# Row sums of the probabilities by accumulating DMA, three of four key tiles split, and rings of seven chunks and five tiles

## The diff under test

The running sum of a unit's probabilities moves from GpSimd's additions to DMAs: the first chunk is copied to `at_sums` from the sync queue, and the other three are added to it by accumulating DMAs that GpSimd issues, two halves to a chunk. GpSimd folds the four tiles into one a step after the unit's end. Three key tiles of four are split now (twelve of sixteen); their parts lie in a ring of five tiles, split in pieces of two and one (or one, one and one where the ring wraps). The probabilities lie in a ring of seven chunks. The row sums and both output halves of a unit move to one later step, the query projection moves ahead of the scores of the unit's last chunk, and the last unit's sums are turned on TensorE and don't go through DRAM.

```diff
-    STEPS = U * CH + 9
-
-    PAIRED = (2, 2, 2, 2)
-
-    PAIR_AT = (0, max(PAIRED[0::2]))
-    PAIR_ROOM = PAIR_AT[1] + max(PAIRED[1::2])
-    split_at = {kt: n for n, kt in enumerate(kt for kt in range(KT) if kt % KPC < PAIRED[kt // KPC])}
+    LAST_OUT = (U + 1) * CH + 3
+    STEPS = LAST_OUT + 2
+
+    CHUNK_RING, PAIRED, PAIR_RING = 7, 3, 5
+
+    def pieces(n):
+
+        at = PAIRED * n % PAIR_RING
+        return ((0, 2), (2, 1)) if at + 2 <= PAIR_RING else ((0, 1), (1, 1), (2, 1))
+
+    def pair_slots(n, t, count):
+        at = (PAIRED * n + t) % PAIR_RING
+        return slice(at, at + count)
+
+    split_at = {kt: n for n, kt in enumerate(kt for kt in range(KT) if kt % KPC < PAIRED)}
...
+    def outputs(u, c):
+
+        if u == U + 1 and c < 2:
+            return (c,)
+        return (0, 1) if c == 1 and 3 <= u <= U else ()
...
-            p_hi, p_lo = (sb(f"at_p_{part}", [P, PAIR_ROOM, BT], F32R) for part in ("hi", "lo"))
-            prob = [sb(f"at_prob{j}", [P, KT, BT]) for j in range(2)]
+            p_hi, p_lo = (sb(f"at_p_{part}", [P, PAIR_RING, BT], F32R) for part in ("hi", "lo"))
+            prob = sb("at_prob", [P, CHUNK_RING, KPC, BT])
...
-            acc2 = sb("at_acc2", [P, 2, BT])
+            ones = top[:, 0, 0:P]
+            sums = sb("at_sums", [P, KPC, BT])
...
+            def wait_sums(eng, u, c, half):
+                if c == 0:
+                    eng.wait_ge(sums_begun[half], 16 * (u + 1))
+                else:
+                    eng.wait_ge(sums_added[half], 16 * (u * (CH - 1) + c))
...
             def pair(u, c, half):
-                return prob[u % 2][:, c * KPC + 2 * half:c * KPC + 2 * half + 2, :]
+                return prob[:, (u * CH + c) % CHUNK_RING, 2 * half:2 * half + 2, :]
...
+                    def begin_sums(u):
+                        for half in range(2):
+                            sp.wait_ge(exp_done, 2 * u * CH + half + 1)
+                            if u >= 1:
+                                sp.wait_ge(folded, 2 * u - 1 + half)
+                            sp.dma_start(sums_half(half), pair(u, 0, half)).then_inc(sums_begun[half], 16)
...
+                        u, c = divmod(s - SUB, CH)
+                        if c == 0 and 0 <= u < U - 1:
+                            begin_sums(u)
                         u, c = divmod(s, CH)
-                        if c == 2 and 2 <= u < U + 2:
+                        if c == 3 and 2 <= u < U + 1:
                             move_sums(u - 2)
...
-                        for t in range(PAIRED[c], KPC):
-                            pe.wait_ge(exp_done, 2 * (u * CH + c) + t // 2 + 1)
+                        n = u * CH + c
+                        for t in range(PAIRED, KPC):
+                            pe.wait_ge(exp_done, 2 * n + t // 2 + 1)
                             kt = c * KPC + t
-                            nc.tensor.matmul(psum_o[:], v[:, plain_at[kt], half], prob[u % 2][:, kt, :],
-                                             start=(c == 0 and t == PAIRED[c]), stop=False)
-                        pe.wait_ge(p_lo_ready, u * CH + c + 1)
-                        at = PAIR_AT[c % 2]
-                        for t in range(PAIRED[c]):
-                            kt = c * KPC + t
+                            nc.tensor.matmul(psum_o[:], v[:, plain_at[kt], half], prob[:, n % CHUNK_RING, t, :],
+                                             start=(c == 0 and t == PAIRED), stop=False)
+                        for t in range(PAIRED):
+                            pe.wait_ge(p_lo_ready, PAIRED * n + t + 1)
+                            kt, at = c * KPC + t, (PAIRED * n + t) % PAIR_RING
                             last = three(nc, psum_o[:], v_hi[:, split_at[kt], half], v_lo[:, split_at[kt], half],
-                                         p_hi[:, at + t, :], p_lo[:, at + t, :],
-                                         start=False, stop=(c == CH - 1 and t == PAIRED[c] - 1))
-                        last.then_inc(pv_done, 1)
+                                         p_hi[:, at, :], p_lo[:, at, :],
+                                         start=False, stop=(c == CH - 1 and t == PAIRED - 1))
+                            last.then_inc(pairs_weighed, 1)
...
+                    def turn_last_sums():
+                        key = ("sum", U - 1)
+                        claim(key)
+                        pe.wait_ge(folded, 2 * (U - 1) + 1)
+                        for t in range(TPB):
+                            last = nc.tensor.transpose(bank(key)[:, bass.ts(t, P)], acc[:, bass.ts(t, P)], ident[:])
+                        last.then_inc(w_ready, 1)
...
                         pu, pc = divmod(s - PV, CH)
+                        if c == 3 and u + 1 < U:
+                            project(0, *divmod(u + 1, NB))
                         if u < U:
                             score(u, c)
                         if c == 0 and 1 <= u <= U:
                             turn_top(u - 1)
-                        if c == 1 and u + 1 < U:
-                            project(0, *divmod(u + 1, NB))
...
+                        if u == U + 1:
+                            for half in outputs(u, c):
+                                project_out(u - 3, half)
                         if 0 <= pu < U:
                             weigh(pu, pc)
                         if c == 0 and 1 <= u <= U:
                             spread_top(u - 1)
-                        if c == 3 and 2 <= u < U + 2 and u != U:
-                            project_out(u - 2, 0)
-                        if c == 0 and 3 <= u < U + 3 and u != U + 1:
-                            project_out(u - 3, 1)
+                        if u <= U:
+                            for half in outputs(u, c):
+                                project_out(u - 3, half)
+                        if (u, c) == (U + 1, 2):
+                            turn_last_sums()
+                        if s >= LAST_OUT:
+                            project_out(U - 1, s - LAST_OUT)
                         g, pairs = values(s)
...
                     def keep(u, c, half):
                         n = 2 * (u * CH + c) + half
-                        if u >= 2 and half == 0:
-                            act.wait_ge(pv_done, (u - 2) * CH + c + 1)
-                            act.wait_ge(summed, ((u - 2) * CH + c + 1) * 2)
+                        old = u * CH + c - CHUNK_RING
+                        if old >= 0:
+                            if half == 0:
+                                act.wait_ge(pairs_weighed, PAIRED * (old + 1))
+                            wait_sums(act, *divmod(old, CH), half)
...
-                    def split_hi(u, c):
-                        n = u * CH + c
-                        act.wait_ge(exp_done, 2 * n + 1)
-                        if n >= 2:
-                            act.wait_ge(pv_done, n - 1)
-                        at = PAIR_AT[c % 2]
-                        nc.scalar.activation(p_hi[:, at:at + PAIRED[c], :], prob[u % 2][:, c * KPC:c * KPC + PAIRED[c], :],
-                                             ACT.Copy).then_inc(p_hi_ready, 1)
+                    def split_hi(u, c, t, count):
+                        n, m = u * CH + c, PAIRED * (u * CH + c) + t + count - 1
+                        act.wait_ge(exp_done, 2 * n + (t + count - 1) // 2 + 1)
+                        if m >= PAIR_RING:
+                            act.wait_ge(*pair_free(m - PAIR_RING))
+                        nc.scalar.activation(p_hi[:, pair_slots(n, t, count), :], prob[:, n % CHUNK_RING, t:t + count, :],
+                                             ACT.Copy).then_inc(p_hi_ready, count)
...
                                 exp(eu, ec, half)
-                                if half == 0:
-                                    split_hi(eu, ec)
-                        if c == 1 and u + 1 < U:
-                            project_hi(0, *divmod(u + 1, NB))
+                                for t, count in pieces(s - SUB):
+                                    if (t >= 2) == half:
+                                        split_hi(eu, ec, t, count)
+                            if c == 3 and half == 0 and u + 1 < U:
+                                project_hi(0, *divmod(u + 1, NB))
                         if s < 3:
...
                     def sum_groups(u):
-
-                        dve.wait_ge(sum_ready, u + 1)
-                        nc.vector.transpose(acc_turned[:], acc[:]).then_inc(row_sums, 1)
+                        turned = top[:, (u + 1) % 2, :]
+                        dve.wait_ge(folded, 2 * (u + 1))
+                        nc.vector.transpose(turned, acc[:]).then_inc(row_sums, 1)
                         dve.wait_ge(row_sums, 4 * u + 1)
                         if u >= 1:
-                            dve.wait_ge(group_sums_stored, 64 * u)
+                            dve.wait_ge(sums_moved, 80 * (u - 1) + 64)
```

(141 more changed lines are left out.)

46 lines of the change are left out of this document (21 added, 25 removed).

## The program it belongs to

```python
B, S, D = x.shape
q = _mxfp4_matmul(x, wq_codes, wq_scales) + bq
k = _mxfp4_matmul(x, wk_codes, wk_scales) + bk
v = _mxfp4_matmul(x, wv_codes, wv_scales) + bv
q = q.reshape(B, S, NUM_HEADS, HEAD_DIM)
k = k.reshape(B, S, NUM_HEADS, HEAD_DIM)
v = v.reshape(B, S, NUM_HEADS, HEAD_DIM)
scores = jnp.einsum('bqhd,bkhd->bhqk', q, k) / jnp.sqrt(jnp.float32(HEAD_DIM))
attn = jax.nn.softmax(scores, axis=-1)
out = jnp.einsum('bhqk,bkhd->bqhd', attn, v).reshape(B, S, NUM_HEADS * HEAD_DIM)
return _mxfp4_matmul(out, wo_codes, wo_scales) + bo
...
x = x + _L1_attn_ref(_layernorm(x, axis=-1), ...)
```

## Where the time went without the edit

| | |
|---|---|
| time, median of 3 | 2693.77 us (2691.39 to 2694.98) |
| profiled execution | 2695.6 us, its span 2693.8 us |
| TensorE clock granted, mean | 0.988 |
| TensorE busy | 2562.2 us, 95% |
| VectorE busy | 2153.8 us, 80% |
| ScalarE busy | 1669.6 us, 62% |
| GpSimd busy | 2180.4 us, 81% |
| DMA | 93.73 MB; hardware queue 11.1%, software queue 0.8% of 16 engines |

### One profiled run, no edit

One profiled execution on the slowest core, in us unless ns is written; L12 is line 12 of the kernel. 1 busy time (PEld: TensorE's weight loads), 2 busy tenths in 40 slices (PEclk: granted clock), 3 DMA queues, 4 the chain that ended last, 5 costly groups with the idle time before them and its releaser, 6 DMA issues. The chain is left out here.

```text
span 2693.8 us, 32626 instructions
## 1 busy us (share of the span) xinstructions
PE 2562.2 (95%) x10837; PEld 1849.5 (69%) x10837; DVE 2153.8 (80%) x3080; ACT 1669.6 (62%) x1914; POOL 2180.4 (81%) x1109
## 2 busy tenths in 40 slices
PE   7986999799999999999999999999999999996998
PEld 2333776677777777777777777776777777764877
DVE  5767676588888888888888888888888888887365
ACT  2234232477767777776777677767767777775165
POOL 2543899299989998998899899889989998997466
PEclk9998999999999999999999999999999999998999
DMA  2002565100000000000000000000000000003721
GB/s 72 0 0 67 162 175 172 34 13 5 9 19 3 13 5 17 5 10 5 17 13 1 21 5 9 5 17 5 9 21 1 13 5 9 1 5 68 250 71 56
DMA packets 122488, 93.73 MB, mean 35 GB/s; under 512 B 55423, under 2 KB 110962, under 8 KB 122067
## 3 DMA queue, kind: packets, MB, share of 16 engines
q1 hardware_dynamic: 119346, 84.43, 11.1%
q0 software_dynamic: 2976, 7.22, 0.8%
HBM read 64.95 MB, written 27.56 MB: 34 GB/s over the span
## 5 line engine op out<-in xcount | busy, mean ns | idle before, releaser
L1940 DVE TENSOR_TENSOR at_top<-at_psum_s,at_top 128x512 f32<-128x512 f32 x960 | 662.0, 690 | 190.1 <-ACT at_prob L1847 166.9
L1847 ACT ACTIVATE at_prob<-at_psum_s 128x1024 f32<-128x1024 f32 x512 | 521.4, 1018 | 347.4 <-PE at_psum_s L883 347.4
L2079 POOL TENSOR_TENSOR at_p_lo<-at_prob,at_p_hi 128x1024 fp32r<-128x1024 f32 x256 | 616.3, 2408 | 4.7 <-PE at_psum_o L883 3.5
L1853 ACT ACTIVATE at_prob<-at_prob 128x1024 f32<-128x1024 f32 x512 | 538.5, 1052 | 109.0 <-DVE at_prob L1929 107.7
L1929 DVE TENSOR_TENSOR at_prob<-at_prob,at_psum_m 128x1024 f32<-128x1024 f32 x512 | 604.0, 1211 | 0.0
L2108 POOL TENSOR_TENSOR at_acc<-at_acc,at_prob 128x1024 f32<-128x1024 f32 x189 | 453.3, 2398 | 82.7 <-ACT at_prob L1853 71.1
L1772 PE MATMUL at_psum_o<-at_prob,at_v 128*128 128x512 f32 x1024 | 483.1, 594 | 7.6 <-issue 3.7
L2112 POOL TENSOR_TENSOR at_acc<-at_acc,at_prob 128x1024 f32<-128x1024 f32 x189 | 454.8, 2406 | 0.0
L881 PE MATMUL at_psum_s<-at_q_hi,sw_gate_up_hi 128*128 128x512 f32 x1024 | 402.6, 393 | 5.4 <-DVE sw_gate_up_lo L1921 5.4
L882 PE MATMUL at_psum_s<-at_q_lo,sw_gate_up_hi 128*128 128x512 f32 x1024 | 401.5, 392 | 0.0
L883 PE MATMUL at_psum_s<-at_q_hi,sw_gate_up_lo 128*128 128x512 f32 x1024 | 400.3, 391 | 0.0
(11 more groups left out here) (348 smaller groups left out, 4602.9 us busy)
## 6 DMA issues: line engine op xcount, KB each, us to landing
ef_gate_up<-in_ef_gate_up SPq DMA_DIRECT2D x8, 1024.0 KB, 13.3
at_wq_split<-lf_pieces SPq DMA_DIRECT2D x8, 512.0 KB, 2.9
at_wk_split<-lf_pieces SPq DMA_DIRECT2D x8, 512.0 KB, 3.4
at_wv_split<-lf_pieces SPq DMA_DIRECT2D x8, 512.0 KB, 3.0
at_wo_split<-lf_pieces SPq DMA_DIRECT2D x8, 512.0 KB, 3.7
at_sum_rows<-at_group_sums SPq DMA_DIRECT2D x256, 2.0 KB, 1.5
ef_down<-in_ef_down SPq DMA_DIRECT2D x8, 512.0 KB, 12.6
ef_rows_in<-ef_zeros SPq DMA_DIRECT2D x23, 128.5 KB, 6.8
```

What stands on the lines that cost most here:

```text
L1847: nc.scalar.activation(pair(u, c, half), psum_s[:, 2 * half:2 * half + 2, :], ACT.Copy).then_inc(kept, 1)
L1853: nc.scalar.activation(part, part, ACT.Exp, scale=SCALE).then_inc(exp_done, 1)
L1940: nc.vector.tensor_tensor(top[:, u % 2, :], psum_s[:, t, :], top[:, u % 2, :], ALU.max).then_inc(maxed, 1)
L2079: nc.gpsimd.tensor_tensor(p_lo[:, at, :], part, p_hi[:, at, :].bitcast(F32), ALU.subtract).then_inc(p_lo_ready, 1)
```

## Forecast, written ahead of the run

TensorE was taken to bound the attention stage: 2694 - 39 (split tiles) - 2 (last unit's sums) + 4 (new short waits) = 2657 us, with a range of 2640 to 2684 in eight cases of ten.

## On the chip

Slower: a run takes 1.7% more time than it did.

| | before | after |
|---|---|---|
| time, median | 2694.38 us (2691.39 to 2695.73) | 2740.53 us (2738.99 to 2743.84) |
| ratio | | 1.0174, 95% interval 1.0157 to 1.0192 |
| profiled execution, its span | 2695.6, 2693.8 us | 2741.63, 2739.8 us |
| TensorE busy | 2562.2 us | 2556.9 us |
| ScalarE busy | 1669.6 us | 1840.8 us |

The kernel became 1.7% slower: 46 us more, where 37 us less had been forecast, and outside the range. The times of before in this table are those measured beside the changed kernel.

The account below looks back on a forecast made before the run.

Parts of the forecast that it names:

- Only TensorE's own work, or a new wait of it, moves the time: Attention stage: TensorE sets the pace, busy 1843 of 1870 us from 570 to 2440 us.
- the term for the waits: TensorE in the attention stage: 4 us added for new short waits, as a chunk's third split tile is ready later.
- VectorE keeps nearly all its work: VectorE in the attention stage, 87% busy: its work was expected to stay nearly the same; no time was set for it.
- The gain of the split tile: Weighing on TensorE: one float32 key tile per chunk becomes three float32r passes, saving 0.15 us a tile, 39 us over 256.
- The 2 us for the last unit's sums: End of attention: the last unit's sums no longer travel through DRAM, estimated to save 2 us.
- GpSimd keeping up: GpSimd in the attention stage: split tiles, fold and accumulating DMAs take 6.0 of the 7.4 us a chunk has.
- The rival named in the forecast: Accumulating DMAs cost GpSimd 2.5 us each or land too slowly for the chunk ring: about 2890 us; slower given 0.13.

## Afterwards

### Why the prediction was wrong

The time from the start of a chunk's first score to that of the next, in us, averaged over six pairs of heads (steps 32 to 223), for two kinds of unit: one in the middle of a head, and one whose last step stands beside the first key projection. A unit has four steps, a chunk each; "changed" is the whole change.

| step of the unit | before | before, new order alone | changed, two split tiles | changed | changed, lo part first |
|---|---|---|---|---|---|
| middle: second | 7.26 | 7.35 | 7.38 | 7.22 | 7.22 |
| third | 5.83 | 8.26 | 8.28 | 8.29 | 7.16 |
| fourth | 6.55 | 6.12 | 6.17 | 6.18 | 6.89 |
| first of the next | 8.66 | 6.75 | 6.75 | 6.59 | 6.58 |
| beside a key projection: second | 7.25 | 7.35 | 7.38 | 7.22 | 7.22 |
| third | 5.83 | 8.26 | 8.29 | 8.28 | 7.16 |
| fourth | 6.56 | 6.12 | 6.17 | 6.19 | 6.90 |
| first of the next | 8.98 | 8.12 | 8.12 | 7.96 | 7.95 |
| sum of all 32 steps of two heads | 242.3 | 248.2 | 248.8 | 248.1 | 244.5 |

**The main cause.** The changed order of the outputs, row sums and query projection makes TensorE wait for VectorE. Put alone into the kernel before, with two split tiles and no DMA sums, it took 2739.07 us against 2695.61 of the kernel before, measured beside it. That is 43 us, where the whole change cost 46 (2740.53 against 2694.38). The query projection (1.4 us) moved into the third step, so that step should have gone from 5.83 to 7.23; it went to 8.26. The extra 1.0 us is the wait for the lo part of the unit's output, which VectorE must read out of the PSUM tile `at_psum_o` before TensorE may write there again; with that lo part taken ahead of one subtraction, the step fell to 7.16, and 27 us of the 46 came back (2713.22 us). In the new order VectorE has four output additions (1.66 us) and a subtraction (1.21 us) ahead of it, and they start only when TensorE has made both halves, just ahead of scores that last 2.7 us. One second step in eight, the one with two value projections behind it, also grew, from 10.07 to 11.61 us: TensorE waits there for the output additions (9.6 us in all against 0.6 before).

**"Only TensorE's own work, or a new wait of it, moves the time" held; the term for the waits was mis-sized.** The forecast set 4 us for new short waits and looked for them at the third split tile. As the kernel became 46 us slower with 39 us less work on TensorE, new waits cost an estimated 85 us. The records show 48 us of them in the stretch from 570 to 2440 us (idle 75 us against 27), and they hide the start of each gap. At the split tiles TensorE hardly waits (4 us of idle time ahead of all split tiles in the changed kernel). The forecast looked at the busy share of VectorE, 87%, found that "VectorE keeps nearly all its work", and left it. The work was the same; the moment at which it had to be done was not. The diff showed it: both halves and the sums in one step, ahead of the operation that frees `at_psum_o`.

**The gain of the split tile was right as work and wrong as time.** A chunk with three split tiles does take some 0.15 us less of TensorE, as forecast: the second and the first step of a unit fell from 7.38 to 7.22 and from 6.75 to 6.59 against the changed kernel with two. In the third and fourth step nothing comes out (8.28 and 8.29; 6.17 and 6.18), as TensorE waits for VectorE in the one and at the end of the other, and the waits grow by as much: 37 waits for the output's lo part from 28.9 to 36.0 us, 29 for the query's from 5.0 to 10.0. In units that project keys the second step grew by 0.7 us. TensorE's waits for the lo part of a key projection on VectorE, 11 us in all, are in the kernel with three split tiles and not in that with two. That ScalarE's extra copies push it back (438 us of them against 271) is argued, not shown. Together 39 us of less work became about 4 us: 2744.97 us with two split tiles, 2740.53 with three, a difference known to within about 6 us. The 2 us for the last unit's sums can't be seen either: from the start of the last chunk's scores to the end the profiled executions took 280.8 us before and 283.6 after, with other changes in that stretch too.

**GpSimd keeping up was right.** The forecast gave it 6.0 us of work in a chunk of 7.4. It issues an accumulating DMA in 0.97 us, and is busy 76% of the stage, which is 5.9 us of the 7.75 that a chunk takes. The rival named in the forecast, slow issue or slow landing that holds the chunk ring, did not come: with the accumulations left out the time did not fall (2753.9 us against 2740.5; 30 of the 32 steps of two heads the same within 0.1 us), and TensorE waited for no DMA. GpSimd itself did: between 600 and 2400 us it stood 97 us ahead of splits until earlier additions had landed, and TensorE hardly waited for the split parts.

**What the DMA sums do cost is a later place for the outputs.** With the old order and the DMA sums the kernel took 3013.83 us, and VectorE waited 189 us for row sums. They come later than GpSimd's, so the outputs have to stand later; that they had to stand both in one step was not shown. Taken beside the kernel before with the new order (2739.07), the DMA sums and the ring of seven chunks with two split tiles cost some 6 us more (2744.97). The intervals of the two ratios (1.0141 to 1.0175 and 1.0174 to 1.0208) just touch, so a cost of this size is likely but hardly larger than the noise.

**Undoing one wait uncovers the next.** With the lo part moved ahead of the subtraction the time fell to 2713.22 us. The third step lost 1.1 us and the fourth gained 0.7, as the first scores of the next unit now wait for the query's lo part (31.5 us instead of 10.0). The query projection moved back as well gave 2736.23 us: these are three results in one step, with two PSUM banks to hold them, and TensorE waited 45.9 us until VectorE had read the query out of one. In the changed kernel the waits for the lo parts of the output and of the query are 46 us of idle time between 600 and 2400 us; how to place the two output halves and the query projection without either was left open.

The steps of before had a wait too, 15 us at the spreading of the maximum, and the new order removes it (the first step of a middle unit, 8.66 to 6.75 us with the order alone, where the output half that moved away is 0.7). That is why the middle units come out even (28.30 to 28.28 us), and those beside a key projection, where TensorE didn't wait before, lose 1.0 us (28.62 to 29.65). Over the eight units of two heads the whole change costs 5.8 us: 0.8, 1.2, 1.1 and 0.8 in the first four, 0.1 and nothing in the two middle ones, 1.0 and 0.8 in the last two. Eight pairs of heads make 46 us.

### What to carry to other kernels

When a change reorders work, list for each tile that the bottleneck engine needs back what now stands ahead of its release on the other engines, and compare that sum with the work the bottleneck has in hand; a busy share of 87% did not tell of it here. A saving on the bottleneck engine counts only in the steps in which it doesn't wait for another. An asynchronous path that frees an engine can be paid for by its latency: what hangs on its result has to move, and the move has its own price.

### What the runs showed of the hardware

An accumulating DMA of 512 KB within SBUF landed after 5.3 us (median of 378), a plain copy of the same size from the sync queue after 2.9; and 2 KB DMAs on the sync queue went from 1.5 to 2.8 us beside them. At a DMA share of 0.68 TensorE waited for none of them, and with the accumulations left out (share 0.13) no step of it became shorter.

A VectorE copy of 128x4 values from SBUF to SBUF took 0.2 us in most places and up to 2.28 us where GpSimd was running a 2.40 us operation, ending with it. In the changed kernel each of the 63 reciprocals of that size lay beside a running GpSimd operation, and took 0.18; a tensor_reduce to 128x4 took 0.17. The Trainium skill, "SBUF — State Buffer", section "Who interferes with whom", says that copies can enter the modes that share ports with GpSimd, and that the one that comes second is blocked for the whole instruction. The copy's 2.28 us agree with that.
